# Statistics of a layer norm, spread over the partitions by small matmuls instead of through memory

**Profiler page.** The page is one execution under the profiler, slowest core; times in us unless marked ns, Lnnn a source line. Parts: engine busy times, 40 slices in busy tenths (PEclk is TensorE's granted clock), DMA queues, the critical chain, the costliest instruction groups (busy, mean ns, idle before and its releaser), DMA issues. The chain is left out here.

```text
span 3249.8 us, 44730 instructions; the slowest of 8 cores (3232.8 to 3249.8 us)
## 1 busy us (share of the span) xinstructions
PE 3007.4 (93%) x14576; PEld 1445.6 (44%) x14576; DVE 1708.1 (53%) x2534; ACT 1001.7 (31%) x1828; POOL 945.3 (29%) x996
## 2 busy tenths in 40 slices
PE   7788919999999999999999999999997999999998
PEld 3333404444444444444455555555554444444443
DVE  5467806364453636445167777777775323323342
ACT  3233402122121212112156666666664101001110
POOL 0000011112112111211236566655666322122230
PEclk9899959999999999999999999999998999999999
DMA  8868842222313223111442233223324222222101
GB/s 226 172 219 263 282 63 74 76 89 64 98 62 88 75 75 88 58 64 61 133 134 88 79 118 117 79 80 116 121 76 137 74 77 76 72 75 72 49 17 42
DMA packets 111830, 327.13 MB, mean 101 GB/s; under 512 B 22000, under 2 KB 23280, under 8 KB 105200
## 3 DMA queue, kind: packets, MB, share of 16 engines
q1 hardware_dynamic: 82320, 231.93, 24.2%
q0 software_dynamic: 29280, 92.33, 8.3%
HBM read 215.12 MB, written 109.08 MB: 100 GB/s over the span
## 5 line engine op out<-in xcount | busy, mean ns | idle before, releaser
L714 PE MATMUL pb<-ln,ra 128*128 128x512 bf16 x2560 | 642.4, 380 | 70.4 <-PEq L514 70.4
L643 DVE TENSOR_TENSOR qst<-pb,qst 128x512 bf16<-128x512 f32 x192 | 132.7, 691 | 597.2 <-ACT qst L597 400.5
L714 PEld LDWEIGHTS pb<-ln,ra 128*128 128x128 bf16 x2560 | 251.0, 98 | 385.1 <-issue 92.3
L1058 POOL TENSOR_TENSOR psr<-psr,sring 128x512 f32<-128x512 f32 (+3 forms) x288 | 335.5, 1165 | 252.7 <-ACT sring L890 245.8
L467 PE MATMUL pb<-w2hl,w1hl 128*128 128x512 bf16 x1536 | 343.4, 387 | 66.5 <-DVE w2hl L386 66.5
L1259 PE MATMUL pb<-ln,rb 128*128 128x512 bf16 x1536 | 335.8, 381 | 6.0 <-DVE ln L1211 6.0
L714 PE MATMUL pb<-rb,ln 128*128 128x512 bf16 x1536 | 332.8, 379 | 0.0
L597 ACT CAST qst<-pb 128x512 bf16<-128x512 f32 x192 | 112.3, 585 | 692.1 <-PE pb L714 692.1
L740 POOL DMA_DIRECT2D qk_s<-qst x128 | 86.5, 676 | 728.7 <-DVE qst L643 728.7
L953 DVE TENSOR_TENSOR pring<-sring,pring 128x512 bf16<-128x512 f32 (+1 forms) x320 | 269.2, 841 | 7.3 <-ACT sring L890 7.2
L467 PEld LDWEIGHTS pb<-w2hl,w1hl 128*128 128x128 bf16 x1536 | 152.3, 99 | 257.2 <-issue 83.8
(11 more groups left out here) (115 smaller groups left out, 3764.7 us busy)
## 6 DMA issues: line engine op xcount, KB each, us to landing
w1f<-w SPq DMA_DIRECT2D x64, 512.0 KB, 5.2
qk_s<-qst POOLq DMA_DIRECT2D x128, 256.0 KB, 2.5
w2f<-w2t SPq DMA_DIRECT2D x64, 256.0 KB, 4.7
xnat<-x SPq DMA_DIRECT2D x32, 512.0 KB, 4.9
xT<-xt SPq DMA_DIRECT2D x64, 256.0 KB, 4.0
am_s<-amb POOLq DMA_DIRECT2D x64, 256.0 KB, 3.7
v_s<-qst POOLq DMA_DIRECT2D x128, 128.0 KB, 2.4
ra<-qk_s SPq DMA_DIRECT2D x16, 1024.0 KB, 9.2
```

The source lines that it names most:

```text
L643: e.tensor_tensor(qst[T % 4][:, 512:1024], pb[T % 4][:], qst[T % 4][:, 0:512], op=OP.subtract).then_inc(dve_lo, 1)
L714: inst = e.matmul(pb[T % 4][:], st_, mv_, start=(c == 0 and p == 0), stop=(c == NCH - 1 and p == 2))
L1058: e.tensor_tensor(ps[:, c0:512], ps[:, c0:512], sl(g, c0), op=OP.add).then_inc(pool_sum, 1)
```

**Old kernel.**

| what | value |
| --- | --- |
| time, median of 3 runs | 3260.18 us (3253.32 to 3715.29) |
| the profiled execution | 3251.3 us; its span 3249.8 us, on the slowest core (cores: 3232.8 to 3249.8) |
| busy in the span | TensorE 93%, VectorE 53%, ScalarE 31%, GpSimd 29% |
| TensorE busy at 400 to 440, 440 to 480 us | 11.64 of 40 us, 0 of 40 us; granted clock 0.69, 0.50 |
| TensorE waits in the setup for the low part of W2 (`w2hl`) | 66.5 us in 6 waits, the longest 19.0 |
| GB/s at 40 to 80, 80 to 120 us | 254, 72, with a DMA busy share of 0.87, 0.80 |
| landing of a 512 KB tile of x after its issue | 4.9 us (median) |
| statistics stores, issue to landing | 12.5 and 19.8 us (first two), 19.1 and 34.8 us (last two) |
| bn_stats of a tile and its bn_aggr | 1.28 us, 0.21 us |

**Reference program.**

```python
def _layernorm(x, axis=-1, eps=1e-5):
    m = jnp.mean(x, axis=axis, keepdims=True)
    v = jnp.var(x, axis=axis, keepdims=True)
    return (x - m) / jnp.sqrt(v + eps)

# x: (16, 2048, 1024) float32; 4 heads of 256; attention per group of batches
# attn(h):
#   q, k, v = split(h @ Wq.T), split(h @ Wk.T), split(h @ Wv.T)
#   attn    = softmax(causal(q k^T)) v
#   sq      = elu(q) + 1
#   A_mem   = (sq mem) / (sq z + 1e-6)
#   out     = (g A_mem + (1 - g) attn) @ Wo.T + bo,   g = sigmoid(betas)
# ffn(h): (h W1[g]^T + b1[g]) W2[g]^T + b2[g], eight groups g, one per core
x = x + attn(layernorm(x))
x = x + ffn(layernorm(x))
```

**Patch.** The inputs `b1`, `bo`, `b2` and `z` come in laid out as [128, columns], so that their loads read rows. The constants are loaded at n = 2 and `mem` at n = 4 instead of at n = 0. The setup takes the statistics of the first 8 tiles of x alone; those of block n + 2 are taken in the projection of block n, groups 17 to 22, from tiles that SyncE loads one at a time. `stat_s` and its stores and loads are gone. In their place, for the mean and then for 1/sd, four fp32 matmuls per block have one column of the statistics, broadcast along the free axis, as the stationary operand and the identity as the moving one, and ScalarE copies the bank to `mB` or `rB`. Block 0 has them in the middle of the setup, block n + 1 in the projection of block n after groups 1 and 4. The second xT load stands ahead of the waits for the stores.

```diff
-                b1_in.rearrange("(c p) -> p c", p=128)   # also bo, b2, z
+                e.dma_start(out=b1s[:], in_=b1_in[:]).then_inc(ld_b1, 16)
...
+    def load_xn(e, k):
+        if k >= 1:
+            e.wait_ge(dve_bn, k)
+        e.dma_start(out=xnat[:], in_=x_r[k]).then_inc(ld_xn, 16)
...
+    def stat_tile(e, k):
+        m, i = k // 4, k % 4
+        e.wait_ge(ld_xn, 16 * (k + 1))
+        if k >= 1:
+            e.wait_ge(dve_bn, k)
+        for j in range(2):
+            e.bn_stats(bst[:, 6 * j:6 * j + 6],
+                       xnat[:, j * 512:j * 512 + 512]).then_inc(dve_bs, 1)
+        e.wait_ge(dve_bs, 2 * k + 2)
+        if m >= 2:
+            e.wait_ge(pe_sb, 2 * (m - 1))
+        e.bn_aggr(mv[m % 2][:, 2 * i:2 * i + 2], bst[:]).then_inc(dve_bn, 1)
...
+    def stat_pe(e, m, w, bank):
+        e.wait_ge(dve_rs, m + 1)
+        src, step = ((mv, 2), (rs1, 1))[w]
+        for a in range(4):
+            inst = e.matmul(
+                bank[:, a * 128:a * 128 + 128],
+                src[m % 2][:, a * step:a * step + 1].broadcast_to([128, 128]),
+                idnf[:], start=True, stop=True)
+        inst.then_inc(pe_sb, 1)
+
+    def stat_copy(e, m, w, bank):
+        e.wait_ge(pe_sb, 2 * m + w + 1)
+        if m >= 2:
+            e.wait_ge(dve_ln, 8 * (m - 1))
+        e.copy((mB, rB)[w][m % 2][:], bank[:]).then_inc(act_sb, 1)
+
     def load_xt(e, m):
         b, t = m // 4, m % 4
-        for w, dst in enumerate((mB, rB)):
-            e.wait_ge(st_stat[min(m, 1)], 32)
-            if m >= 2:
-                e.wait_ge(dve_ln, 8 * (m - 1))
-            e.dma_start(out=dst[m % 2][:],
-                        in_=stat_s[w, m * 512:m * 512 + 512]
-                        .partition_broadcast(128)).then_inc(ld_stat, 16)
...
+    def w_at(n):
+
+        return (n - 2) // 2 if n >= 2 and n % 2 == 0 else 31 if n == 63 else -1
+
+    def x_at(n):
+
+        return (n - 5) // 2 if 5 <= n <= 19 and n % 2 == 1 else -1
...
             if n == 34:
                 load_xt(e, 0)
+        load_xt(e, 1)
         for i in range(2):
             e.wait_ge(st_m[i], 16 * 8)
         e.wait_ge(st_wo, 16 * 8)
-        load_xt(e, 1)
...
     def setup_tensor(e):
         for n in range(2 * NI):
+            if n == NI:
+                e.wait_ge(ld_const, 16 * 5)
+                for w in range(2):
+                    e.wait_ge(dve_m, w + 1)
+                    stat_pe(e, 0, w, pb[w])
...
-        store_stat(e, 0, 0, 4)
         store_m(e, 0)
...
         store_m(e, 1)
-        store_stat(e, 1, 4, NX)
...
     def proj_sync(e):
         for n in range(2, NBLK):
+            for k in range(4 * n, 4 * n + 4):
+                load_xn(e, k)
             load_xt(e, n)
...
     # proj_scalar, group i of block n
+                if i in (3, 6) and n + 1 < NBLK:
+                    stat_copy(e, n + 1, i // 6, pb[7])
+                if i == 21 and n + 2 < NBLK:
+                    stat_sd(e, n + 2)
     # proj_vector
+                if n + 2 < NBLK:
+                    if 17 <= i < 21:
+                        stat_tile(e, 4 * (n + 2) + i - 17)
+                    if i == 22:
+                        stat_rs(e, n + 2)
     # proj_tensor
+                if i in (1, 4) and n + 1 < NBLK:
+                    w = i // 4
+                    if w == 1 or n >= 1:
+                        e.wait_ge(act_sb, 2 * n + 2 + w)
+                    stat_pe(e, n + 1, w, pb[7])
```

More of the change, by code:

```diff
@@ L41, in _build_nc @@
     wot = dram("wot", [D, D], "ExternalInput")
-    bo_in = dram("bo", [D], "ExternalInput")
+    bo_in = dram("bo", [128, NCH], "ExternalInput")
     beta_in = dram("betas", [H], "ExternalInput")
     mem_in = dram("mem", [H, HD, HD], "ExternalInput")
-    z_in = dram("z", [H * HD], "ExternalInput")
+    z_in = dram("z", [128, 2 * H], "ExternalInput")
     w1_in = dram("w1", [INTER, D], "ExternalInput")
     w2t_in = dram("w2t", [INTER, D], "ExternalInput")
-    b1_in = dram("b1", [INTER], "ExternalInput")
-    b2_in = dram("b2", [D], "ExternalInput")
+    b1_in = dram("b1", [128, NI], "ExternalInput")
+    b2_in = dram("b2", [128, NCH], "ExternalInput")
     idn_in = dram("idn", [128, 128], "ExternalInput")
@@ L59, in _build_nc @@
     m_s = dram("m_s", [128, 2, NCH, D], dt=BF16)
-    stat_s = dram("stat_s", [2, NTOK])
     x_r = x_in.rearrange("(k p) d -> k p d", p=128)
@@ L69, in _build_nc @@
     w2t_r = w2t_in.rearrange("(c p) d -> c p d", p=128)
-    stat_r = stat_s.rearrange("w (k p) -> w p k", p=128)
     def sb(stack, n, w, dt=F32):
@@ L126, in _build_nc @@
     dve_rs = sem("dve_rs")
-    st_stat = [sem(f"st_stat{i}") for i in range(2)]
+    pe_sb = sem("pe_sb")
+    act_sb = sem("act_sb")
     st_wo = sem("st_wo")
@@ L139, in _build_nc @@
     ld_xt = sem("ld_xt")
-    ld_stat = sem("ld_stat")
     dve_xc = sem("dve_xc")
@@ L215, in _build_nc @@
     xT = sb(ea, "xT", 4096)
+    xnat = sb(ea, "xnat", 1024)
+    bst = sb(ea, "bst", 12)
+    mv = [sb(ea, f"mv{i}", 8) for i in range(2)]
+    sd1 = [sb(ea, f"sd1_{i}", 4) for i in range(2)]
+    rs1 = [sb(ea, f"rs1_{i}", 4) for i in range(2)]
     def ln_sub(e, m, c, lnt):
         e.wait_ge(ld_xt, 128 * (m + 1))
-        e.wait_ge(ld_stat, 32 * (m + 1))
+        e.wait_ge(act_sb, 2 * (m + 1))
         e.tensor_tensor(xT[:, c * 512:c * 512 + 512],
@@ L242, in ln_lo, with stat_sd, stat_rs @@
                         op=OP.subtract).then_inc(dve_lnl, 1)
+    def load_xn(e, k):
[14 more added lines that the diff above has]
+        e.bn_aggr(mv[m % 2][:, 2 * i:2 * i + 2], bst[:]).then_inc(dve_bn, 1)
+    def stat_sd(e, m):
+        e.wait_ge(dve_bn, 4 * (m + 1))
+        if m >= 2:
+            e.wait_ge(dve_rs, m - 1)
+        e.activation(sd1[m % 2][:], mv[m % 2][:, 1:8:2], AF.Sqrt,
+                     bias=small[:, 0:1]).then_inc(act_sd, 1)
+    def stat_rs(e, m):
+        e.wait_ge(act_sd, m + 1)
+        if m >= 2:
+            e.wait_ge(pe_sb, 2 * (m - 1))
+        e.reciprocal(rs1[m % 2][:], sd1[m % 2][:]).then_inc(dve_rs, 1)
+    def stat_pe(e, m, w, bank):
[9 more added lines that the diff above has]
+        e.wait_ge(pe_sb, 2 * m + w + 1)
+        if m >= 2:
+            e.wait_ge(dve_ln, 8 * (m - 1))
+        e.copy((mB, rB)[w][m % 2][:], bank[:]).then_inc(act_sb, 1)
     def load_xt(e, m):
         b, t = m // 4, m % 4
-        for w, dst in enumerate((mB, rB)):
-            e.wait_ge(st_stat[min(m, 1)], 32)
-            if m >= 2:
-                e.wait_ge(dve_ln, 8 * (m - 1))
-            e.dma_start(out=dst[m % 2][:],
-                        in_=stat_s[w, m * 512:m * 512 + 512]
-                        .partition_broadcast(128)).then_inc(ld_stat, 16)
         for c in range(NCH):
@@ L270, in _build_nc @@
     mst = [sb(e1, f"mst{i}", 1024, BF16) for i in range(2)]
-    xnat = sb(e1, "xnat", 1024)
     bacc = sb(e1, "bacc", 1024)
     b1s = sb(e1, "b1s", NI)
[L274 to L277, removed]
     betab = sb(e1, "betab", H)
+    def w_at(n):
+        return (n - 2) // 2 if n >= 2 and n % 2 == 0 else 31 if n == 63 else -1
+    def x_at(n):
+        return (n - 5) // 2 if 5 <= n <= 19 and n % 2 == 1 else -1
     def fold_done(e, n):
@@ L300, in setup_sync @@
             if n == 0:
[L301 to L304, removed]
+                e.dma_start(out=b1s[:], in_=b1_in[:]).then_inc(ld_b1, 16)
+            if n == 2:
+                for dst, src in ((idnf, idn_in), (cmf, cmask_in), (boT, bo_in),
+                                 (b2T, b2_in), (zT, z_in)):
                     e.dma_start(out=dst[:], in_=src[:]).then_inc(ld_const, 16)
[L306 to L309, removed]
+            if n == 4:
                 for h in range(H):
@@ L314, in setup_sync @@
                                     in_=mem_r[h, c01]).then_inc(ld_mem, 16)
-            k = n // 2
-            if n % 2 == 0:
+            k = w_at(n)
+            if k >= 0:
                 if k >= 1:
@@ L320, in setup_sync @@
                             ).then_inc(ld_ws, 16)
[L321 to L324, removed]
+            k = x_at(n)
+            if k >= 0:
+                load_xn(e, k)
             if n == 34:
                 load_xt(e, 0)
+        load_xt(e, 1)
         for i in range(2):
@@ L351, in setup_scalar @@
                     e.copy(wost[:, 0:1024], wsin[:]).then_inc(act_wsh, 1)
-            if n == 2:
+            if n == 8:
                 e.wait_ge(ld_mem, 16 * 8)
@@ L356, in setup_scalar @@
                            xT[:, j * 512:j * 512 + 512]).then_inc(act_memh, 1)
-            if n == 9:
-                e.wait_ge(dve_bn, 4)
+            if n in (13, 21):
+                m = (n - 13) // 8
                 e.wait_ge(pool_ones, 4)
-                e.activation(sd1[:, 0:4], mv[:, 1:8:2], AF.Sqrt,
-                             bias=small[:, 0:1]).then_inc(act_sd, 1)
+                stat_sd(e, m)
             if 41 <= n < 57 and n % 2 == 1:
@@ L370, in setup_scalar @@
                     e.copy(mst[g % 2][:, 0:512], pb[it][:]).then_inc(act_m, 1)
```

(36 more changed lines are left out.)

**Estimate beforehand.** TensorE was taken to bound setup and projections except where it stands still; -56 - 19 - 8 - 4 + 14.6 + 2 was summed to -70 us, giving 3188 us, range 3167 to 3224.

**After the run.** New time over old: 0.9742, so faster.

The changed kernel took 3177.22 us (median of 4 runs, 3168.44 to 3183.55) against 3253.32 to 3265.18 before (median 3260.18): a ratio of 0.9742, 95% interval 0.9712 to 0.9773. It is some 84 us faster.

The account below looks back on a forecast made before the run.

Parts of the forecast that it names:

- The stop at the end of the setup: Setup's end: without the statistics stores and with xT loaded earlier, the block ends 2.6 us after the last fold store; 56 us less.
- Moving the xT load ahead of the waits: Setup's end: second xT load moved ahead of the waits, counted with the removed stores in the 56 us gain.
- the wait at the first statistics stores: Setup, 92 to 111 us: TensorE waits 19.0 us where the first statistics stores run; 19 us counted as gained.
- the wait at the small vectors: Early setup: TensorE waits 11.1 us while four-byte loads of the small vectors pass; 8 us counted as gained.
- the turn between the halves: Middle of the setup: the turn there was forecast to cost 2 us.
- The term of 4 us: Setup: 4 us gained from slower matmuls after each stop and the two broadcast loads saved near 233 us.
- The price of the small fp32 matmuls: TensorE: 128-column fp32 matmuls at 0.26 us each, eight for each of seven blocks, cost 14.6 us.
- VectorE's room: Projections: VectorE gets 1.5 us per tile of x inside a matmul group of 5.1 us, and has room.
- The danger that these waits stop TensorE for 154 us: Projections: VectorE's waits for 24 tiles hold up TensorE, 154 us return, about 3341 us; slower by over 2% got 0.04.

**Why the prediction was right, and where it was off.**

The prediction was 3188 us, in a range of 3167 to 3224; measured were 3177.22. It forecast a gain of 70 us: 56 from the stop of TensorE between the setup and the projections, 29 net within the setup, less 14.6 in the projections. (Its terms add up to 70.4, which from the 3260.18 us before gives 3189.8 and not 3188.)

The main cause of the measured outcome is the stores of the statistics, which put down every value as an element of four bytes by itself. With those stores alone laid out by rows, the statistics still going through memory and no matmul added, the projections ended 67.8 us sooner than before, of the 79.6 us of the changed kernel, and the kernel took 3165.89 us, a ratio of 0.9726. Each of the last stores carries 14 KB, and the second took 34.8 us to land; by rows it took 2.4. In the kernel with the stores by rows the values come back in another order and half of the mean's are variances, so it moves the same bytes but does not compute the layer norm. Its total time is no longer than the changed kernel's only because that one met a lower clock on four cores in the later stages: its quickest core took 12 us less.

So the prediction was right about the place, the stores and the wait behind them. It left open what made these stores slow: that the elements of four bytes did it, and not the way through memory, came out of the runs.

- The stop at the end of the setup, said to shrink by 56 us: it went from 69.8 to 18.7 us, by 51. The reading was right that the stores, and the issue of the xT load behind them, made it. It stayed 5 us longer than forecast for two reasons. TensorE started 4.1 us after the last store of the fold instead of 2.6. And that store went out later: over the cores 14.5 us after the setup's last matmul, against 10.4 with only the statistics stores changed, 12.4 with the new order of the loads as well, and 12.7 in the changed kernel with the xT load put back. So about 2 us of it came with the new order and about 2 with the early xT load. The new order puts a piece of the output weights into the last step, and ScalarE, which has to empty the fold's last banks, first waits there for that buffer; on core 6:

```profile
367.41 1.04 ACT L395 CAST wost<-wsin 128x1024 bf16<-128x1024 f32 x1 [6.32 <-DMA wo_s<-wost]
368.36 1.06 ACT L413 CAST mst<-pb 128x512 bf16<-128x512 f32 x2
370.32 0.69 POOL L529 DMA_DIRECT2D wo_s<-wost  x1 [9.97 <-DVE wost L464]
...
386.37 0.69 POOL L538 DMA_DIRECT2D m_s<-mst  x1 [0.24 <-issue]
390.50 1.87 PE L753 MATMUL pb<-ln,ra 128*128 128x512 bf16 x4 [17.88 <-PEq L542]
```

  Moving the xT load ahead of the waits, counted as part of the gain, is therefore worth under 2 us: with the load put back the stop was 20.5 us.
- The term that was mis-sized lies within the setup: 19 for the wait at the first statistics stores, 8 for the wait at the small vectors, 4 for the slower matmuls after each stop and for the broadcast loads, less 2 for the turn between the halves. That is 29 us, and it measured 41.9 (last matmul at 411.6 and at 369.7 us). Over the cores the wait at the stores went from 19.3 us to nothing, as forecast. The one at the small vectors went from 10.6 to nothing, where 8 were counted: with the vectors alone by rows 3.3 us of it stayed, and the new order of the loads took the rest. The term of 4 us was the one most too small. It measured about 12: the wait in the fold's second half went from 8.7 to 2.6, and the other 5.9 are mostly matmuls that no longer run at the lower of the two clocks after a stop. TensorE was busy at a granted clock of 0.5 for 27.6 us of the setup before and for 11.9 in the changed kernel (means over the cores); on core 6 a group of 24 matmuls after the stop at the first stores took 7.0 us before, and 5.3 with the stores by rows, where that stop is gone. The turn cost nothing: its wait fell from 14.3 to 12.5 us, and the small matmuls in it take 1.8.
- The price of the small fp32 matmuls in the projections, said to be 14.6 us at 0.26 us for one of 128 columns: the 56 of them took 14.8 us busy, and the stage grew by 13.3 us. Halving and halving again the 1.04 us of a 512-column fp32 matmul was the right way to price them.
- VectorE's room for the statistics of 24 tiles of x, moved out of the setup into the projections: it waited 30.6 us for them on core 6, in 18 waits of at most 3.1 us, and none of it reached TensorE, whose waits there are 19.2 us against 19.1 before. The danger that these waits stop TensorE for 154 us did not come about. Nor did moving the tiles help: with 20 of the 24 back in the setup, the setup's last matmul was at 368.2 us and the projections took 1145.8, against 369.7 and 1147.4.

The forecast and the time thus lie 11 us apart, the setup's 13 us more and the stop's 5 us less being the larger parts. They have opposite signs, so that the two lie as close is partly luck. Some of what is left is not the change's: attention took 871.9 us on average in the kernel before, and in the changed one 875.9 in one execution and 859.6 in another, longer where the granted clock was lower (888 us at 0.95 on one core, 858 at 0.99 in the other execution). What sets the clock in that stage was not tried and stays open.

What the small matmuls bring by themselves is little: with the loads as in the change and the statistics through memory by rows, the kernel took 3164.44 us, a ratio of 0.9705, beside 0.97 for the changed kernel in the same set of runs. That kernel, too, gets the statistics in the wrong order. The matmuls, with what goes with them, save 17.6 us up to the start of the projections and cost 13.2 us in them.

**What to carry to other kernels.**

Before a route through memory is replaced, lay its transfers out so that each partition's values lie side by side, and time that alone: here this small edit had 67.8 of 79.6 us. A version of it that gives each token its own values was not run; the mean's values would have to lie together in SBUF, and the tiles of x or the loads behind the stores to follow the new order. Look in the DMA view for stretches with a high busy share and few GB/s, and for landings many times their usual median; what was issued just before them is the suspect, even if it moves only 2 KB. And take a matmul that is added to a stage bound by TensorE at its full price (14.8 us of matmuls made the projections 13.3 longer), while work added to an engine with room there costs little (20 tiles' statistics on VectorE, at most 1.6 us).

**What the runs showed that was not expected.**

Two stores of 2 KB in elements of four bytes made loads of 512 KB, on the other queue, land after 28.1 us instead of 5.2 (17.5 to 33.5 over the cores), and held the core to 5 to 41 GB/s for about 25 us. The damage beside them was larger than their own 12.5 and 19.8 us.

The count of packets does not give these stores away. The page of the kernel before has 22000 packets under 512 B; with the stores by rows it has 21872, though the projections ended 67.8 us sooner, and with the small vectors by rows 15344, though they ended only 4.8 us sooner.

Stops followed one another: with the first wait of the setup cut by 7.3 us on average, the next one grew by 2.7 and the setup ended only 3.7 us sooner.
